# The GRU and the hyperbolic layer of a four-layer graph network rebuilt on one Trainium2 core

**Profiler page.** One profiled execution on the slowest core, in us unless ns is written; L12 is line 12 of the kernel. 1 busy time (PEld: TensorE's weight loads), 2 busy tenths in 40 slices (PEclk: granted clock), 3 DMA queues, 4 the chain that ended last, 5 costly groups with the idle time before them and its releaser, 6 DMA issues.

```text
span 2036.4 us, 26803 instructions
## 1 busy us (share of the span) xinstructions
PE 1862.3 (91%) x9132; PEld 1445.7 (71%) x9132; DVE 1686.8 (83%) x2376; ACT 1386.1 (68%) x1292; POOL 0.9 (0%) x8
## 2 busy tenths in 40 slices
PE   7989988688872999999999999999999999999997
PEld 3555554455652999999877777888888887877776
DVE  0788887798988898989678888888888888888997
ACT  1645554555546999999967777777777777776664
POOL 0000000000000000000000000000000000000000
PEclk9999999799985999999999999999999999999998
DMA  9855565477760555555578989999999999999993
GB/s 393 308 211 205 189 225 194 181 259 253 268 227 1 186 187 168 182 185 170 182 266 331 331 330 330 339 341 341 344 346 344 344 346 346 343 340 345 349 343 138
DMA packets 75801, 545.29 MB, mean 268 GB/s; under 512 B 8544, under 2 KB 8544, under 8 KB 9824
## 3 DMA queue, kind: packets, MB, share of 16 engines
q1 hardware_dynamic: 75744, 544.51, 73.3%
HBM read 542.38 MB, written 2.10 MB: 267 GB/s over the span
## 4 chain that ended last, share of the span: by engine, by line
PE 54%; DVE 20%; ACT 14%; issue 11%; DMA 1%; DVEq 0%; SPq 0%; ACTq 0%
PE acc L374 45%; PE epi L374 6%; ACT ring L698 4%; DVE t L892 4%; ACT work L727 4%; ACT mask L709 3%; DVE adj_lo L892 3%; DVE sc L892 2%; PE epi L553 2%; DVE sc L895 2%; ACT adj_hi L788 2%; DVE work L892 2%; DVE stats L903 1%; DVE t L895 1%; DMA ring<-in_adj 1%
## 5 line engine op out<-in xcount | busy, mean ns | idle before, releaser
L892 DVE TENSOR_TENSOR adj_lo<-ring,adj_hi 128x2048 fp32r<-128x2048 f32 x383 | 872.4, 2290 | 175.8 <-ACT adj_hi L788 173.4
L788 ACT ACTIVATE adj_hi<-ring 128x2048 fp32r<-128x2048 f32 x383 | 729.9, 1912 | 98.3 <-PE acc L374 97.1
L374 PE MATMUL acc<-adj_hi,value_hi 128*128 128x512 f32 x1280 | 535.1, 418 | 4.8 <-DVE adj_lo L892 4.8
L374 PE MATMUL acc<-adj_lo,value_hi 128*128 128x512 f32 x1280 | 500.7, 391 | 0.0
L374 PE MATMUL acc<-adj_hi,value_lo 128*128 128x512 f32 x1280 | 500.7, 391 | 0.0
L374 PE MATMUL acc<-x_gru,work 128*128 128x128 f32 x2048 | 278.5, 280 | 18.8 <-ACT work L727 18.0
L374 PEld LDWEIGHTS acc<-adj_hi,value_hi 128*128 128x128 f32 x1280 | 241.2, 188 | 71.6 <-issue 24.6
L374 PEld LDWEIGHTS acc<-adj_lo,value_hi 128*128 128x128 f32 x1280 | 241.2, 188 | 66.2 <-issue 19.0
L374 PEld LDWEIGHTS acc<-adj_hi,value_lo 128*128 128x128 f32 x1280 | 240.9, 188 | 51.2
L374 PEld LDWEIGHTS acc<-x_gru,work 128*128 128x128 f32 x2048 | 249.8, 193 | 33.4 <-ACT work L727 32.5
L892 DVE TENSOR_TENSOR ring<-ring,xT 128x4096 f32<-128x4096 f32 x32 | 141.6, 4425 | 31.9 <-ACT mask L709 29.5
(11 more groups left out here) (139 smaller groups left out, 1718.3 us busy)
## 6 DMA issues: line engine op xcount, KB each, us to landing
ring<-in_adj SPq DMA_DIRECT2D x448, 1024.0 KB, 4.8
ring<-in_adj_rows SPq DMA_DIRECT2D x64, 1024.0 KB, 5.1
xT<-in_x_feats SPq DMA_DIRECT2D x1, 2048.0 KB, 25.7
out<-x_gru SPq DMA_DIRECT2D x8, 256.0 KB, 5.3
x_in<-in_x_nodes SPq DMA_DIRECT2D x1, 1792.0 KB, 9.9
w<-in_weights SPq DMA_DIRECT2D x1, 1024.0 KB, 13.1
x_in<-in_x_nodes SPq DMA_DIRECT2D x1, 256.0 KB, 4.1
brow<-in_rows SPq DMA_DIRECT2D x1, 256.0 KB, 13.9
```

Source lines behind the costliest of these rows:

```text
L374: return nc.tensor.matmul(o, lhsT, rhs, start=start, stop=stop)
L788: nc.scalar.activation(adj_hi[hi_buffer(p, c)][:, :, :], ring[:, c, :, :], ACT.Copy).then_inc(hi_ready, 1)
L892: return v.tensor_tensor(o, a, b, op)
```

**Starting point.**

| | before |
|---|---|
| median of 3 runs | 2040.24 us (2036.99 to 2040.85) |
| the profiled execution, its own time | 2038.2 us |
| span of its trace | 2036.4 us |
| PE (TensorE) busy | 1862.3 us, 91% |
| DVE (VectorE) busy | 1686.8 us, 83% |
| ACT (ScalarE) busy | 1386.1 us, 68% |
| granted TensorE clock, mean share of full speed | 0.969 |
| read from HBM | 542.38 MB, 267 GB/s over the span |

**Computes.**

```python
    def _L0_gnn_ref(states, adj, W_msg, b_msg, W_ih, W_hh, b_ih, b_hh):
        ...
        agg = adj @ states
        msg = jax.nn.relu(agg @ W_msg.T + b_msg)
        return _gru_cell(msg, states, W_ih, W_hh, b_ih, b_hh)
...
    def _L1_gnn_ref(x, adj, embed, layer, embed_bias, layer_bias):
        ...
        def h_mul(x, W):
            return exp_map_zero(log_map_zero(x) @ W)
        h = h_mul(x, embed)
        h = h_add(h, embed_bias[None, :])
        neigh = exp_map_zero(adj @ log_map_zero(h))
        out = h_mul(jnp.concatenate((x, neigh), axis=1), layer)
        out = h_add(out, layer_bias[None, :])
        return out
...
    x = _layernorm(x + _L0_gnn_ref(x, adj, ...), axis=-1)
    x = _layernorm(x + _L1_gnn_ref(x, adj, ...), axis=-1)
    x = _layernorm(x + _L2_gnn_ref(x, adj, ...), axis=-1)
    x = _layernorm(x + _L3_gnn_ref(x, ..., adj, adj, ...), axis=-1)
```

**Change tried.**

- The GRU aggregates messages made first: `adj @ (x @ W_msg.T)` takes the place of `(adj @ x) @ W_msg.T`. The node-major copy of x is no longer loaded.
- In the GRU pass six chunks of a block are split, and two are whole; four and four before. Block 0, all whole before, is split in the same way.
- The products of `embed` and of the upper half of `layer` become one product of 260 columns, with extra columns that give each row's dot products with the biases and with the attention vector; the product with the lower half of `layer` gets such columns too. Row sums over tiles on VectorE go, or become squares with accumulation on ScalarE.
- The hyperbolic factors are made for groups of three, three and two blocks at once (tiles of 128 x 12 or 128 x 8) at listed places, and not for each block.
- In the hyperbolic pass blocks 0 and 1 are both aggregated whole, their first six chunks of each ahead of the last two of each, and the last GRU block's epilogue lies among them. Before, block 0 alone was whole.
- The loops over blocks in these two passes are written out.

```diff
--- before.py
+++ after.py
-HI_BUFS, GRU_HI_BUFS = 4, 2
-
-WHOLE_CHUNKS = {GRU: (0, 1, 2, 5), HYPER: (0, 1, 7)}
-
...
+GRU_SLOTS = {0: "gates", 3: "turn", 5: "back", 6: "node"}
+GRU_TAIL_SLOTS = {0: "gates", 2: "turn", 5: "back", 6: "node"}
+LIFT_GROUPS = ((0, 1, 2), (3, 4, 5), (6, 7))
+LIFT_CALLS, HYPER_CALLS = 5, 6
+LIFT_STAGES = {(4, 0): (0, (1,)), (4, 2): (0, (2,)), (4, 4): (0, (3,)),
+               (5, 0): (0, (4,)), (5, 2): (0, (5,)), (5, 4): (0, (6,)), (6, 0): (0, (7,)),
+               (7, 0): (1, (1,)), (7, 1): (1, (2,)), (7, 2): (1, (3,)), (7, 3): (1, (4,)),
+               (7, 4): (1, (5,)), (7, 5): (1, (6,))}
+HYPER_STAGES = {(3, 5): (0, (2,)), (3, 6): (0, (3,)),
+                (4, 3): (0, (4,)), (4, 4): (0, (5,)), (4, 5): (0, (6, 7)), (4, 6): (0, (8,)),
+                (5, 2): (0, (9, 10)), (5, 3): (0, (11,)),
+                (6, 4): (1, (2,)), (6, 5): (1, (3,)),
+                (7, 2): (1, (4,)), (7, 3): (1, (5,)), (7, 4): (1, (6, 7)), (7, 5): (1, (8,)),
+                (7, 6): (1, (9, 10))}
+HYPER_ACT = {(3, 5): (0, (1,)), (3, 6): (0, (2,)),
+             (4, 2): (0, ("squares", 3)), (4, 4): (0, (4,)), (4, 5): (0, (5,)), (5, 3): (0, (6,)),
+             (6, 4): (1, (1,)), (6, 5): (1, (2,)), (6, 6): (1, ("squares", 3)),
+             (7, 3): (1, (4,)), (7, 4): (1, (5,))}
...
+            def make_messages(c):
+                if c == 0:
+                    pe.wait_ge(msg_loaded, 16)
+                if c in (0, 1, 4):
+                    pe.wait_ge(feats_loaded[(0, 1, 4).index(c)], 16)
+                if c >= len(e):
+                    pe.wait_ge(x_raw_ready, c - len(e) + 1)
+                for q in range(QT):
+                    j = c * QT + q
+                    last = mm(e[c % len(e)][:, q * P:(q + 1) * P], xT[:, j * P:(j + 1) * P],
+                              weight(W_MSG))
+                last.then_inc(x_made, 1)
+            def gru_gates(b):
+                if b == 0:
+                    pe.wait_ge(params_loaded, 48)
+                pe.wait_ge(msg_ready, b + 1)
+                feats = xT[:, b * BW:(b + 1) * BW]
+                for g in range(2):
+                    mm(e[1 + g][:, :], weight(W_IH + g * P), t[0][:, :], stop=False)
+                    last = mm(e[1 + g][:, :], weight(W_HH + g * P), feats, start=False)
+                last.then_inc(mm_done, 1)
+                mm(e[4][:, :], weight(W_HH + 2 * P), feats)
+                mm(e[3][:, :], weight(W_IH + 2 * P), t[0][:, :]).then_inc(mm_done, 1)
...
+            def gru_node(b):
+                if b == 0:
+                    pe.wait_ge(ext_ready, 1)
+                pe.wait_ge(turned_back, b + 1)
+                for q in range(QT):
+                    last = mm(e[1 + q][:, 0:NODE_ALL], t[5][:, q * P:(q + 1) * P],
+                              w[:, W_NODE:W_NODE + NODE_ALL])
+                last.then_inc(mm_done, 1)
...
+            def whole_chunk(p, b, c, value):
+                pe.wait_ge(adj_loaded[c], (b + p * BLOCKS) * 16 + 16)
+                for q in range(QT):
+                    j = c * QT + q
+                    last = mm(acc[:, b % 2, :], value[q], ring[:, c, q, :],
+                              start=j == 0, stop=j == TILES - 1)
+                last.then_inc(adj_used, 1)
+            def parts_chunk(p, b, c, hi, lo, value_hi, value_lo, bank):
+                pe.wait_ge(lo_ready, split_count(p, b, c))
+                for q in range(QT):
+                    j = c * QT + q
+                    mm(acc[:, bank, :], value_hi[q], hi[:, q, :], start=j == 0, stop=False)
+                    mm(acc[:, bank, :], value_hi[q], lo[:, q, :], start=False, stop=False)
+                    last = mm(acc[:, bank, :], value_lo[q], hi[:, q, :],
+                              start=False, stop=j == TILES - 1)
+                last.then_inc(adj_used, 1)
+            def gru_chunk(b, c):
+                if whole(GRU, c):
+                    if b == 0:
+                        pe.wait_ge(x_raw_ready, c + 1)
+                    whole_chunk(GRU, b, c, [x_raw[:, c, q, :] for q in range(QT)])
+                else:
+                    m = split_chunks(GRU).index(c)
+                    if b == 0:
+                        pe.wait_ge(x_lo_ready, m + 1)
+                    parts_chunk(GRU, b, c, gru_hi[hi_buffer(GRU, c)], adj_lo[:, c, :, :],
+                                [x_hi[:, c, q, :] for q in range(QT)],
+                                [x_lo[:, m, q, :] for q in range(QT)], b % 2)
+            def hyper_chunk(b, c):
+                j = [c * QT + q for q in range(QT)]
+                if b < 2 or whole(HYPER, c):
+                    if b == 0:
+                        pe.wait_ge(nodes_ready, c + 1)
+                    whole_chunk(HYPER, b, c, [lifted[:, k, :] for k in j])
+                else:
+                    if b == 2:
+                        pe.wait_ge(value_lo_ready, split_chunks(HYPER).index(c) + 1)
+                    parts_chunk(HYPER, b, c, adj_hi[hi_buffer(HYPER, c)], adj_lo[:, c, :, :],
+                                [hyper_hi[:, k, :] for k in j],
+                                [hyper_lo[:, k, :] for k in j], b % 2)
...
+            make_messages(0)
+            for c in range(CHUNKS):
+                if c + 1 < CHUNKS:
+                    make_messages(c + 1)
+                gru_chunk(0, c)
+            for b in range(1, BLOCKS):
+                for c in range(CHUNKS):
+                    gru_chunk(b, c)
+                    gru_slot(b - 1, c, GRU_SLOTS)
+            order = [(b, c) for part in (range(HYPER_PAIR), range(HYPER_PAIR, CHUNKS))
+                     for b in range(2) for c in part]
+            for n, (b, c) in enumerate(order):
+                hyper_chunk(b, c)
+                gru_slot(BLOCKS - 1, n, GRU_TAIL_SLOTS)
+            hyper_out(0)
+            for b in range(2, BLOCKS):
+                for c in range(CHUNKS):
+                    hyper_chunk(b, c)
+                    if c == 0:
+                        hyper_out(b - 1)
+                    if (b, c) == (SCORE_PERIOD, SCORE_AT):
+                        for s in LIFT_GROUPS[0]:
+                            hyper_score(s)
+            hyper_out(BLOCKS - 1)
...
+            def message(c):
+                act.wait_ge(x_made, c + 1)
+                made = e[c % len(e)].rearrange("p (q f) -> p q f", q=QT)
+                if whole(GRU, c):
+                    nc.scalar.activation(x_raw[:, c, :, :], made, ACT.Copy).then_inc(x_raw_ready, 1)
+                else:
+                    nc.scalar.activation(x_hi[:, c, :, :], made, ACT.Copy).then_inc(x_hi_ready, 1)
+            def relu(b):
+                act.wait_ge(adj_used, used(GRU, b, CHUNKS - 1))
+                if b == 0:
+                    act.wait_ge(params_loaded, 48)
+                nc.scalar.activation(t[0][:, :], acc[:, b % 2, :], ACT.Relu,
+                                     bias=cols[:, C_MSG:C_MSG + 1]).then_inc(msg_ready, 1)
...
+                relu(b - 1)
+                round_chunk(GRU, b, 4)
+                lift_stage(b, 0)
+                gates(b - 1)
+                candidate(b - 1)
+                lift_stage(b, 1)
+                round_chunk(GRU, b, 5)
+                lift_stage(b, 2)
+                round_chunk(GRU, b, 6)
+                gru_root(b - 1)
+                lift_stage(b, 3)
+                round_chunk(GRU, b, 7)
+                turn_copy(b - 1)
+                lift_stage(b, 4)
+                if b + 1 < BLOCKS:
+                    round_chunk(GRU, b + 1, 2)
+                node_copy(b - 1)
+                node_squares(b - 1)
+                if b + 1 < BLOCKS:
+                    round_chunk(GRU, b + 1, 3)
+                lift_stage(b, 5)
...
+            def gru_lift(g, k):
+                blocks = LIFT_GROUPS[g]
+                i = lift_out(g, k - 1)
+                rows, n, f, first, second = group_of(g, i)
+                if k in (2, 3, 4, 5, 6):
+                    dve.wait_ge(lift_done, lift_call(g, k - 1))
+                if k == 1:
+                    then(ts(f(U), gru_mv[:, rows, 1], LN_EPS, None, ALU.add))
+                    then(v.reciprocal(f(U), f(U)))
+                    then(stt(x_sq[:, rows], gru_mv[:, rows, 1], float(F), f(U),
+                             ALU.mult, ALU.mult))
+                    dve.wait_ge(sums_ready, blocks[-1] + 1)
+                    v.tensor_copy(f(Q), y_sq[:, rows]).then_inc(lift_asked, 1)
+                if k == 2:
+                    atanh_ask(g, first, lift_asked, second, lift_all[:, rows, F])
+                if k == 3:
+                    atanh_end(g, i)
+                    tanh_ask(g, lift_asked)
...
+            def hyper_stage(g, k):
+                blocks = LIFT_GROUPS[g]
+                call = {2: 1, 3: 2, 4: 3, 5: 4, 6: 5, 11: 6}
+                i = hyper_out_buffer(g, call.get(k, 0))
+                rows, n, f, first, second = group_of(g, i)
+                if k in call:
```

(241 more changed lines are left out.)

771 lines of the change are left out of this document (354 added, 417 removed).

**After the run.** Faster: a run takes 1.5% less time than it did.

The changed kernel takes 2009.84 us (median of 4 runs, 2009.14 to 2010.27) and the one before 2040.55 us beside it: a ratio of 0.9852, 95% interval 0.9840 to 0.9864. It is faster by 31 us, where 85 were forecast, and outside the forecast range of 1918 to 1990 us.

A forecast was written before the change was run, and what follows sets the result against it. GRU blocks were to come near TensorE's own work, with VectorE below it. Savings of 46 + 28 + 15 less 4 us made 85 us: 1955 us predicted, range 1918 to 1990, chance of faster 0.94.

The forecast's parts named there:

- the first GRU block: Block 0 of the GRU pass: the prediction's sum has no term for it, so its time stays as before.
- the way to the other side: Engines wait in turn, extra subtractions hold every block at 42 us or more: about 2055 us; chance of slower 0.04.
- The seven further GRU blocks: GRU blocks behind the first: VectorE falls below TensorE, a block takes about 33.5 us, saving some 46 us.
- the factors in the last: Block 7 of the GRU pass, with six stages of factors, costs back about 4 us.
- the base: Time of a GRU block before the change, taken as 40.1 us from subtractions five blocks apart.
- TensorE's own work: GRU pass: TensorE busy about 36 us a block before, 1.3 and some 0.9 us less after; a block comes near this.
- The first two hyperbolic blocks: Head of the hyperbolic pass: interleaved whole blocks take 72 us where before it was 69 + 31, saving 28 us.
- The six further hyperbolic blocks: Hyperbolic blocks behind the first two: each gains 2 to 3 us, 15 us together.
- The end of the hyperbolic pass: Where TensorE is busy 8.4 of 50 us: it stays serial and gives nothing.

**Why the prediction was wrong.**

The direction was right, and the size was wrong: 85 us were forecast and 31 measured. The main cause of the shortfall, and the step that failed, is the first GRU block: the sum had no term for it and so left it at its old time, without a reason. The change also moves the message product ahead of that block and splits its chunks, and it chains them: TensorE makes the messages of one chunk only after it has aggregated the chunk two before, ScalarE copies those messages before it rounds the loaded chunk ahead of them, VectorE subtracts after that, and only then can TensorE go on. A chunk took 10.4 us of which its products were 4.57, and the block ended at 76.6 us instead of 41.3: 35 us lost. With the messages made three chunks ahead, and nothing else changed, that block ended at 40.7 us, the next pass began 36.0 us sooner, and the kernel took 1978.7 us, 31 us less by the medians and inside the forecast range of 1918 to 1990. So the loss lay on the path. The forecast had named engines that wait for each other in turn as the way to the other side, but for every block of the GRU pass, at 42 us or more; it came in the first one, and the others took 34.3 us on average.

That ScalarE could not round a chunk that had been loaded, because a copy stood ahead of it that waited for TensorE, is its program order at work: ScalarE stood idle 8 us at that copy. The Trainium skill, TensorE: Matmul & The Clock Gate, Architectural detail, says that the queues of ScalarE and VectorE are strictly first in, first out; the trace agrees.

**The seven further GRU blocks** were forecast at 33.5 us, 46 us saved in all, less 4 for the factors in the last. They took 34.3 on average and saved 34.2 us. Most of the error was the base: 40.1 us a block before was read over five blocks, and all seven averaged 39.2, which is 6 us in all. That the time came near the forecast is partly luck: blocks without factors took 32.2 us, and the three that carry several stages of them 35.1, 36.9 and 40.0, so the factors cost 15 us in three blocks and not 4 in one. That a block would come down to TensorE's own work was right where no factors were worked on: TensorE was busy 94.08 of 96.60 us there. That VectorE's epilogue held the blocks back before is supported: with 14 us a block of idle sums put back on VectorE, the blocks went from 34.4 to 42.8 us and the kernel to 2070.7 us in its one run, although TensorE had no more to do.

**The first two hyperbolic blocks** were forecast to save 28 us, from 100 to 72, and saved 22.8, from 89.2 to 66.4. Both sums were too long, and the errors cancelled in part. The forecast took 385.1 us as the end of block 0 before, but the row it read (24 products from 371.90 us) holds two chunks of block 1, which are 6.9 us; and block 1 took about 27 us, not 31. After the change the waits came to 2.6 us where 7 had been allowed. With the two blocks aggregated in turn and not interleaved, TensorE stood 17.2 us before the last rows came, the pair ended 18 us later, and the kernel took 2029.6 us. The interleaving is about four fifths of that saving.

**The six further hyperbolic blocks** were forecast to save 15 us, 2 to 3 each, and saved 9.9. Blocks 3 and 6 ran at 26.0 us with TensorE busy throughout, and blocks 4, 5 and 7, which carry most of the factors of whole groups, took 37.7, 33.3 and 32.9. The forecast gave each block the same gain; but the factors are bunched, and VectorE, busy 15 of the 26 us in blocks 3 and 6, did not work ahead there. ScalarE's copy of a finished block, which waits for its last product, stood ahead of the rounding of the next block's chunks, and VectorE waited up to 13.5 us there. With the first two roundings put ahead of the copy, the long blocks took 30.7, 27.6 and 30.2 us and the kernel 1997.6 us, so 12 us had been lost to that order.

**The MLP rounds**, where the change does nothing by design, grew by 5.6 us in the profile. Rounds 0, 2 and 4 lost about 0.3 us a block (24.48 us before, 24.82 after, in round 2) because the tile that lends its room to their low parts now begins at another place; with two tiles moved by 128 bytes these rounds were fast again and rounds 1 and 3 slow.

The end of the hyperbolic pass gave nothing, as forecast (50.8 us before, 49.3 after). The gain is thus 34 us in the GRU blocks behind the first, 23 in the first two hyperbolic blocks and 10 in the six behind them, of which the first block's chain took back 35 and the MLP's place 6. How the edits add up in one kernel was not tried.

**What to carry to other kernels.**

Price the first and the last turn of a pipelined pass by themselves: a prologue that is made one step ahead, with its hand-over placed in the same streams as the main work, can put every engine in turn and eat what the steady state gains. A wait in an engine's stream holds back all work behind it that is ready; put what waits for the end of a block behind what can already be done for the next one. Averages of busy time say what an engine could do if it could work ahead; look for the wait that keeps it from doing so.

**What the runs showed of the hardware.**

TensorE's products took longer or shorter by the place of a tile (the distances are added up from the sizes of the kernel's tiles). In rounds whose low parts began 118,912 bytes behind the ring's start (a multiple of 128 but not of 256), 72 products took 16.65 us, and 16.36 us in rounds whose low parts began at 135,680 (a multiple of 256). With the starts at 119,040 (a multiple of 256) and 135,808 (not one), the durations changed places. That is 1.8% of the products' time. Which access pays for it, and whether another distance would do, stays open.

The granted clock was 0.86 in the stretch of 10 to 60 us of the changed kernel and 1.00 in the same stretch with the messages ahead. In that block, after each 4.90 us of idle time, all but the first one or two products began some 0.43 us apart, the lower of the two levels (1.2 GHz), and about 0.23 us apart once the clock rose to the upper one (2.4 GHz). The Trainium skill, TensorE: Matmul & The Clock Gate, Wait — 56ns, not 53.3ns?, gives 426.7 and 215.7 ns from start to start for products of 512 columns; the trace agrees with the first, and not with the second: the products here began 0.227 us apart (16.36 / 72).
